# Another order of the same operations on all engines of a graph network kernel

## The chip, the cores and the metric

One core of one Trainium2 chip runs the kernel. The time is the device time of one execution in microseconds, taken as the median of 3 runs.

## The reference, cut to what matters

The input x holds 128 graphs of 128 nodes with 128 features, and adj one 128x128 matrix for each graph. Four graph layers follow each other, each added to its input and layer-normed:

```python
# 1 hyperbolic layer: x_t = artanh(|x|) x/|x| ; s = adj @ x_t ; project(tanh(|s|) s/|s|)
x = layernorm(x + L0(x, adj))
# 2 gated recurrence, 5 steps over the 0/1 adjacency A = (adj != 0)
for l in range(5):
    agg = A^T @ (h @ weight[l])
    r, z = sigmoid(i_r + h_r), sigmoid(i_z + h_z)
    n = tanh(i_n + r * h_n)
    h = (1 - z) * n + z * h
x = layernorm(x + h * mask)
# 3 d = row sums without the diagonal; D^-1/2 adj D^-1/2 @ (x @ W.T + b)
x = layernorm(x + L2(x, adj))
# 4 h = layernorm(x)*gamma+beta ; x + relu(adj @ h @ W_rel + b_rel + h @ W_root)
x = layernorm(x + L3(x, adj))
```

## The kernel before

The 128 graphs are handled in 8 batches of 16, each in 4 groups of 4 graphs (tiles of 128x512). The 5 recurrence steps of the 4 groups make 20 slots for a batch. In each slot every engine runs one group's step of the recurrence (r, the candidate n, the gate z, the aggregate of the next slot, h = z * (h_old - c) + c), and beside it stages of layer 1 of the next batch ("pre") and of layers 3 and 4 of the batch before ("post"). A table of constants says in which slot of 20 a stage runs; HEAD_ and TAIL_ constants say it for the first and the last batch, SET_ ones for the preparation of the weights. Within a slot each engine runs its operations in program order and waits on semaphores for what others make. The matmuls of the recurrence split their float32 operands into a high and a low float16 part.

Of the kernel before, what the change touches and what calls it, by code (L numbers as in the profile page):

```python
# [49 lines left out]
PRE_NORM = 2  # L50
# [20 lines left out]
ADJ_MOVE = 8  # L71
# [26 lines left out]
SET_TURN = 7  # L98
SET_LATE = 11
# [5 lines left out]
SET_END = 19  # L105

HEAD_IN = 9
HEAD_OFF = 10
HEAD_DEG = 10
HEAD_SQ = 0  # L110
# [13 lines left out]
HEAD_V_BN = 14  # L124
# [16 lines left out]
TAIL_LN3 = 4  # L141
TAIL_LN3_POW = 5
TAIL_X3 = 7
TAIL_X3T = 8
TAIL_REL = 9
TAIL_CONV = 10
TAIL_V4 = 12
TAIL_V4_BN = 12
TAIL_LN4 = 13
TAIL_LN4_POW = 14  # L150
TAIL_OUT = 14
# [9 lines left out]
def build(nc, x, adj, nodemask, weight, w_ih, w_hh, b_ih, b_hh, w2, b2, w_rel, b_rel, w_root, gamma, beta, out):  # L161
# [5 lines left out]
    with ExitStack() as ctx:  # L167
# [230 lines left out]
        def _(sp):  # L398
# [27 lines left out]
            def slot(b, t):  # L426
                for m, u in earlier(b, t, 1):
                    if u < SN:
                        split = SN * m + u + 1
                        ge(sp, hl_ready, split)  # L430
                        sp.dma_start_transpose(n_st[:, u % G].rearrange("p s c d -> p (s c) d"),
                                               hs_st[:, u % G].rearrange("p s w -> p (s w)")).then_inc(n_turned[u % G], 16)
                if t == 5 and live(b):
                    at, read = b * BG, G * b
                    ge(sp, s_mask_turned, 1)
                    ge(sp, v2_done, read)
                    sp.dma_start(mask_post[:, :], maskT[:, bass.ds(at, BG)]).then_inc(mask_in, 16)
                    for g in range(G):
                        x1_there = G * b + g + 1
                        ge(sp, x1_ready, x1_there)  # L440
                        sp.dma_start(x1_post[:, g], x1_pre[:, g]).then_inc(x1_post_in[g], 16)
# [16 lines left out]
                if ADJ_MOVE <= t < ADJ_MOVE + G and live(b):  # L458
                    g = t - ADJ_MOVE
                    read, there = G * (b - 1) + g + 1, G * b + g + 1  # L460
                    ge(sp, conv_ps, read)
                    ge(sp, adjT_ready, there)
                    sp.dma_start(adjT_post[:, g], adjT_pre[:, g]).then_inc(adjT_post_in[g], 16)
                for q, g in post(b, t, POST_OUT + 1, TAIL_OUT + 1):
                    at, rows = q * BG + C * g, G * q + g + 1
                    ge(sp, out_ready, rows)
                    dst = out[bass.ds(at, C), :, :].rearrange("c n d -> n c d")
                    sp.dma_start(dst, v4[:, g]).then_inc(out_stored[g], 16)
# [6 lines left out]
        def _(pool):  # L475
# [13 lines left out]
            def slot(b, t):  # L489
                for m, u in earlier(b, t, 1):  # L490
# [4 lines left out]
                    pool.tensor_tensor(d_s[:, u % 2], h_old[:, u % G], c_s[:, u % 2], ALU.subtract).then_inc(d_ready, 1)  # L495
                for p, g in pre(b, t, PRE_OFF, HEAD_OFF):
# [4 lines left out]
                for p, g in pre(b, t, PRE_NORM, HEAD_NORM):  # L501
                    part = slice(C * g, C * g + C)
                    ge(pool, art_max, G * p + g + 1)
                    pool.tensor_tensor(art[:, 1, part], art[:, 0, part], half16[:, 0, part], ALU.pow).then_inc(art_norm, 1)
                for q, g in post(b, t, POST_LN3_POW, TAIL_LN3_POW):
# [56 lines left out]
                for p, g in pre(b, t, PRE_BALL_NORM, HEAD_BALL_NORM):  # L562
                    part = slice(C * g, C * g + C)
                    ge(pool, ball_max, G * p + g + 1)
                    pool.tensor_tensor(ball[:, 1, part], ball[:, 0, part], half16[:, 0, part], ALU.pow)\  # L565
                        .then_inc(ball_norm, 1)
                for q, g in post(b, t, POST_LN4_POW, TAIL_LN4_POW):
# [5 lines left out]
                        .then_inc(ln4_ready, 1)  # L573
                for m, u in earlier(b, t, 1):
# [14 lines left out]
        def _(act):  # L589
# [38 lines left out]
            def slot(b, t):  # L628
# [4 lines left out]
                for p, g in pre(b, t, PRE_X1_HI, HEAD_X1_HI):  # L633
                    ge(act, x1_ready, G * p + g + 1)
                    act.activation(n_first[:, g, 0], x1_pre[:, g], ACT.Copy).then_inc(n_first_hi, 1)
                for m, u in following(b, t):
                    ge(act, agg_ps, S * m + u + 1)
                    act.activation(agg_hi[:, u % 2], p_agg[:, :], ACT.Copy).then_inc(agg_hi_ready, 1)  # L638
                for p in pre_batch(b, t, PRE_ART_LN, HEAD_ART_LN):
                    ge(act, art_step, ART_STEPS * p + 7)  # L640
                    act.activation(art[:, 11], art[:, 7], ACT.Ln).then_inc(art_ln_done, 1)
                    if p == 0:
# [4 lines left out]
                for p, g in pre(b, t, PRE_SQ, HEAD_SQ):
# [4 lines left out]
                    last.then_inc(sumsq_done, 1)  # L652
                for p, g in pre(b, t, PRE_X1, HEAD_X1):
# [3 lines left out]
                for q, g in post(b, t, POST_REL, TAIL_REL):  # L657
                    ge(act, rel_ps, G * q + g + 1)
                    ge(act, conv_ps, G * q + g - 1)
                    act.activation(rel[:, g % 2].rearrange("p c o -> p (c o)"), p_a[:, :], ACT.Copy).then_inc(rel_ready, 1)  # L660
                for p, g in pre(b, t, PRE_SUPSQ, HEAD_SUPSQ):
                    ge(act, sup_ready, G * p + g + 1)
                    ge(act, sup_sq_done, G * p + g)
                    for c in range(C):
                        last = act.activation(act_junk[:, c], v1[:, g, c], ACT.Square, accum_out=col(sup_sq, g, c))
                    last.then_inc(sup_sq_done, 1)
# [18 lines left out]
                for p, g in pre(b, t, PRE_BALL, HEAD_BALL):  # L685
                    part = slice(C * g, C * g + C)
                    ge(act, ball_norm, G * p + g + 1)
                    act.activation(ball[:, 2, part], ball[:, 1, part], ACT.Tanh).then_inc(ball_tanh, 1)
                for q, g in post(b, t, POST_Z, TAIL_Z):
                    ge(act, z_ps, G * q + g + 1)  # L690
                    ge(act, y_ps, G * q + g - 1)
                    act.activation(zT[:, g % 2], p_b[:, :], ACT.Copy).then_inc(zT_ready, 1)
                for p, g in pre(b, t, PRE_IN, HEAD_IN):
                    ge(act, adjT_ps, G * p + g + 1)
                    ge(act, adjT_post_in[g], 16 * p)
# [466 lines left out]
```

## Time and profile before

| | before |
|---|---|
| median of 3 runs | 1060.96 us (1059.24 to 1061.06) |
| profiled execution | 1059.56 us, span 1057.8 us |
| TensorE matmul busy | 963.2 us (91%) |
| ScalarE busy | 877.5 us (83%) |
| VectorE busy | 858.2 us (81%) |
| GpSimd busy | 787.0 us (74%) |
| granted TensorE clock, mean | 0.979 of full |
| chain that ended last | PE 39%, DVE 22%, POOL 19%, ACT 9%, issue 9% |

PE is TensorE's matmuls, PEld its weight loads, DVE VectorE, ACT ScalarE, POOL GpSimd, SP SyncE. L704 is line 704 of the kernel. An idle time is put down to what ended it.

### The profile page before, as it was taken

The numbers are of one execution on the slowest core, as the hardware profiler recorded it, in microseconds if no ns is written. First come the engines' busy times: TensorE is split into PE (matmuls) and PEld (weight loads), VectorE is DVE, ScalarE is ACT, GpSimd is POOL, SyncE is SP. The second block draws the span as 40 slices with busy tenths as digits, with TensorE's granted clock in tenths as the row PEclk, the third lists the DMA queues.
The fourth block names the chain that finished last, engine by engine and source line by source line (L and its number), as shares of the span: only waits on it lengthen the run. The fifth ranks groups of instructions, "written<-read, shape, count | busy, mean of one in ns | idle before, by whom it ended". The sixth has DMA issues, their size and how long they took to land.

```text
span 1057.8 us, 20798 instructions
## 1 busy us (share of the span) xinstructions
PE 963.2 (91%) x6252; PEld 604.3 (57%) x6252; DVE 858.2 (81%) x2742; ACT 877.5 (83%) x1994; POOL 787.0 (74%) x1070
## 2 busy tenths in 40 slices
PE   5498989999999989999899999999899998999955
PEld 3344645675556645576556755566455754666455
DVE  4657698888987898978988889878989789868665
ACT  7687989878998789788998789987898889976643
POOL 4755888778795897868886897958978688865472
PEclk9699999999999999999999999999999999999978
DMA  5244352324623454324523335234533332233201
GB/s 122 43 110 108 79 123 51 81 69 102 121 45 87 90 114 87 81 56 105 128 44 81 88 84 119 55 77 97 123 71 82 71 90 51 51 83 98 60 1 41
DMA packets 233534, 86.43 MB, mean 82 GB/s; under 512 B 173904, under 2 KB 225232, under 8 KB 233424
## 3 DMA queue, kind: packets, MB, share of 16 engines
q1 hardware_dynamic: 231968, 84.38, 35.8%
q8 instruction: 52, 0.85, 0.3%
q10 hardware_dynamic: 1456, 0.72, 0.3%
q14 instruction: 58, 0.48, 0.1%
HBM read 17.90 MB, written 8.39 MB: 25 GB/s over the span
## 4 chain that ended last, share of the span: by engine, by line
PE 39%; DVE 22%; POOL 19%; ACT 9%; issue 9%; DMA 1%; DVEq 0%; POOLq 0%; SPq 0%; ACTq 0%
POOL hs_st L577 5%; POOL d_s L495 5%; DVE h_st L845 3%; DVE p_z L841 3%; DVE res L901 3%; PE p_b L1065 3%; PE p_b L1066 3%; PE p_agg L1029 3%; PE p_a L1087 3%; DVE st L778 3%; POOL deg_pre L583 3%; PE p_n L1011 3%; POOL ball L565 2%; PE p_r L1015 2%; PE p_r L1012 2%
## 5 line engine op out<-in xcount | busy, mean ns | idle before, releaser
L577 POOL TENSOR_TENSOR hs_st<-h_st,hs_st 128x512 f16<-128x512 f32 x128 | 149.4, 1168 | 162.8 <-ACT hs_st L684 162.8
L831 DVE SCALAR_TENSOR_TENSOR p_n<-p_n,bias_hn,r_s 128x512 f32<-128x512 f32 x160 | 120.9, 756 | 119.4 <-ACT r_s L631 119.3
L495 POOL TENSOR_TENSOR d_s<-h_st,c_s 128x512 f32<-128x512 f32 x128 | 162.7, 1271 | 31.1 <-ACT c_s L704 31.0
L631 ACT ACTIVATE r_s<-p_r,bias_rz,down 128x512 f32<-128x512 f32 x160 | 125.0, 781 | 6.4 <-PE p_r L1015 6.3
L679 ACT ACTIVATE p_z<-p_z,bias_rz,down 128x512 f32<-128x512 f32 x160 | 119.8, 749 | 10.3 <-PE p_z L1015 9.0
L704 ACT ACTIVATE c_s<-p_n,bi,down 128x512 f32<-128x512 f32 x160 | 124.0, 775 | 0.3 <-PE p_n L1015 0.3
L684 ACT ACTIVATE hs_st<-h_st 128x512 f16<-128x512 f32 x128 | 80.2, 626 | 49.7 <-DVE h_st L845 49.5
L841 DVE TENSOR_TENSOR p_z<-p_z,d_s 128x512 f32<-128x512 f32 x160 | 110.5, 691 | 6.0 <-POOL d_s L495 4.8
L845 DVE TENSOR_TENSOR h_st<-p_z,c_s 128x512 f32<-128x512 f32 x160 | 110.6, 691 | 5.5
L835 DVE TENSOR_TENSOR agg_lo<-p_agg,agg_hi 128x512 f16<-128x512 f32 x160 | 109.2, 683 | 3.7 <-ACT agg_hi L638 1.6
L624 ACT ACTIVATE res<-res,ln 128x128 f32<-128x128 f32 x256 | 105.4, 493 | 6.6 <-POOL ln L539 4.9
L638 ACT ACTIVATE agg_hi<-p_agg 128x512 f16<-128x512 f32 x160 | 96.4, 603 | 16.7 <-PE p_agg L1029 16.5
L1011 PE MATMUL p_n<-agg_hi,v_hi 128*128 128x512 f16 x160 | 61.3, 383 | 33.5 <-DVE p_n L831 33.1
L1029 PEld LDWEIGHTS p_agg<-linked,n_st 128*128 128x128 f16 x1024 | 67.7, 98 | 32.9 <-DMA n_st<-hs_st 3.4
L1029 PE MATMUL p_agg<-linked,n_st 128*128 128x128 f16 x1024 | 78.1, 219 | 2.0 <-DMA n_st<-hs_st 2.0
L1011 PE MATMUL p_r<-agg_hi,v_hi 128*128 128x512 f16 x160 | 60.6, 379 | 0.0
L1012 PE MATMUL p_r<-agg_hi,v_lo 128*128 128x512 f16 x160 | 60.6, 379 | 0.0
L1015 PE MATMUL p_r<-agg_lo,v_hi 128*128 128x512 f16 x160 | 60.6, 379 | 0.0
L1011 PE MATMUL p_z<-agg_hi,v_hi 128*128 128x512 f16 x160 | 60.6, 379 | 0.0
L1012 PE MATMUL p_z<-agg_hi,v_lo 128*128 128x512 f16 x160 | 60.6, 379 | 0.0
L1015 PE MATMUL p_z<-agg_lo,v_hi 128*128 128x512 f16 x160 | 60.6, 379 | 0.0
L1012 PE MATMUL p_n<-agg_hi,v_lo 128*128 128x512 f16 x160 | 60.6, 379 | 0.0
(207 smaller groups left out, 2901.4 us busy)
## 6 DMA issues: line engine op xcount, KB each, us to landing
x_in<-in_x_dram SPq DMA_DIRECT2D x32, 256.0 KB, 3.4
adj_in<-in_adj_dram SPq DMA_DIRECT2D x32, 256.0 KB, 2.9
x_post<-x_pre SPq DMA_DIRECT2D x32, 256.0 KB, 2.5
adjT_post<-adjT_pre SPq DMA_DIRECT2D x32, 256.0 KB, 2.5
out_dram<-v SPq DMA_DIRECT2D x32, 256.0 KB, 2.5
n_st<-hs_st SPq DMA_TRANSPOSE x128, 3.1
hs_first<-n_first SPq DMA_TRANSPOSE x32, 3.6
res<-in_L_gnn_weight_dram ACTq DMA_DIRECT2D x1, 320.0 KB, 5.7
```

Of the source, the lines that this page charges most:

```text
L495: pool.tensor_tensor(d_s[:, u % 2], h_old[:, u % G], c_s[:, u % 2], ALU.subtract).then_inc(d_ready, 1)
L577: pool.tensor_tensor(hs_st[:, u % G, 1], h_st[:, u % G], hs_st[:, u % G, 0], ALU.subtract)\
L631: act.activation(r_s[:, t % 2], p_r[:, :], ACT.Sigmoid, bias=bias_rz[:, 0:1], scale=down[:, 0:1])\
L679: act.activation(p_zg[t % 2][:, :], p_zg[t % 2][:, :], ACT.Sigmoid, bias=bias_rz[:, 1:2], scale=down[:, 1:2]).then_inc(z_ready, 1)
L704: act.activation(c_s[:, u % 2], p_n[u % 2][:, :], ACT.Tanh, bias=bi[:, 2:3], scale=down[:, 2:3])\
L831: dve.scalar_tensor_tensor(out=p_n[t % 2][:, :], in0=p_n[t % 2][:, :], scalar=bias_hn[:, 0:1], in1=r_s[:, t % 2], op0=ALU.add, op1=ALU.mul ...
L841: dve.tensor_tensor(p_zg[u % 2][:, :], p_zg[u % 2][:, :], d_s[:, u % 2], ALU.mult).then_inc(zd_done, 1)
L845: dve.tensor_tensor(h_st[:, u % G], p_zg[u % 2][:, :], c_s[:, u % 2], ALU.add).then_inc(h_done, 1)
L1011: pe.matmul(bank[:, :], hi, xh, start=start, stop=False, skip_group_check=onto)
L1012: pe.matmul(bank[:, :], lo, xh, start=False, stop=False, skip_group_check=onto)
L1015: return pe.matmul(bank[:, :], hi, xl, start=False, stop=stop, skip_group_check=onto)
L1029: last = pe.matmul(p_agg[:, P * c:P * c + P], n_old[:, g, part, c], linked[:, g, P * c:P * c + P], start=(part == 0), stop=(part == 1))
```

## The change

Every operation, its operands and its waits stay; what changes is in which order an engine runs them within a slot, and in which slot some stages run. Constants that changed:

```diff
-PRE_NORM = 2
+PRE_NORM = 3
-ADJ_MOVE = 8
+ADJ_MOVE = 9
-SET_TURN, SET_LATE, SET_END = 7, 11, 19
+SET_TURN, SET_LATE, SET_END = 8, 12, 20
-HEAD_IN, HEAD_OFF, HEAD_DEG, HEAD_SQ, HEAD_NORM, HEAD_ART_SERIES = 9, 10, 10, 0, 1, 5
+HEAD_IN, HEAD_OFF, HEAD_DEG, HEAD_SQ, HEAD_NORM, HEAD_ART_SERIES = 8, 9, 9, 1, 3, 6
-HEAD_V_BN, HEAD_X1T, HEAD_PAIR, HEAD_DINV = 14, 18, 14, 11
+HEAD_V_BN, HEAD_X1T, HEAD_PAIR, HEAD_DINV = 13, 19, 15, 12
-TAIL_LN3, TAIL_LN3_POW, TAIL_X3, TAIL_X3T, TAIL_REL, TAIL_CONV = 4, 5, 7, 8, 9, 10
+TAIL_LN3, TAIL_LN3_POW, TAIL_X3, TAIL_X3T, TAIL_REL, TAIL_CONV = 5, 6, 8, 9, 10, 11
-TAIL_V4, TAIL_V4_BN, TAIL_LN4, TAIL_LN4_POW, TAIL_OUT = 12, 12, 13, 14, 14
+TAIL_V4, TAIL_V4_BN, TAIL_LN4, TAIL_LN4_POW, TAIL_OUT = 19, 19, 20, 22, 21
```

The order of the blocks in a slot, by engine (names of the stages as in the constants; the recurrence's own operations in small letters):

```diff
 PE
-r n agg CONV z(u) X1T V2 REL Z MM z(v) n(v) IN Y X3T
+r n agg z(u) MM V2 CONV X1T Z REL z(v) n(v) IN Y X3T
 DVE
-LN4 BALL_END BALL_MAX ART_END DEG p_n agg_lo p_z h OUT ART_SERIES V4 V2 V V4_BN Y LN2 V2_BN NORM_MAX V_BN LN Y_BN deg_move LN3 linked
+LN4 linked BALL_END BALL_MAX p_n agg_lo p_z h NORM_MAX Y Y_BN OUT V2 ART_SERIES V4 LN2 LN3 V V2_BN V_BN DEG LN V4_BN ART_END deg_move
 ACT
-r_s X1_HI agg_hi ART_LN CONV SQ X1 REL SUPSQ X2 X3 MM z hs BALL Z IN X1T c_s X3T
+r_s ART_LN agg_hi X1_HI SUPSQ MM CONV REL SQ X3 X1 X2 z hs X3T X1T c_s IN Z BALL
 POOL
-d_s OFF NORM LN3 LN2 XT X1_LO LN BALL_NORM LN4 hs_lo DINV
+NORM d_s XT OFF LN3 X1_LO LN2 LN LN4 BALL_NORM hs_lo DINV
 SP
-n_turned x1_post+mask PAIR load_adj load_x ADJ_MOVE store
+ADJ_MOVE PAIR load_adj n_turned store x1_post+mask load_x
```

## Rows read from the trace of the kernel before

**Rows 1.** Busy time of each engine (instructions), clock and DMA, 440 to 560 us.

```profile
440.00:560.00 120.00, 114.27 (x759) 72.33 (x760) 103.58 (x329) 105.01 (x243) 95.56 (x130) 1.00 0.39 88
```

**Rows 2.** Waits, 200 to 920 us: total, times, longest.

```profile
PEld p_n L1011 <- DVE p_n L831: 46.1, 48, 1.8
...
POOL d_s L495 <- ACT c_s L704: 21.0, 18, 2.5
...
ACT ball L688 <- POOL ball L565: 5.9, 12, 0.5
```

**Rows 3.** Timeline of 537 to 550 us: start, duration, engine, line, operation.

```profile
541.42 0.59 ACT L692 ACTIVATE zT<-p_b 128x512 f32<-128x512 f32 x1
...
541.89 0.78 ACT L704 ACTIVATE c_s<-p_n,bi,down 128x512 f32<-128x512 f32 x1
...
542.56 0.79 ACT L631 ACTIVATE r_s<-p_r,bias_rz,down 128x512 f32<-128x512 f32 x1
```

More of the change, by code:

```diff
@@ L96 @@
 N_LEAD = 0
-SET_TURN = 7
-SET_LATE = 11
+SET_TURN = 8
+SET_LATE = 12
 SET_ROWS = 10
@@ L104 @@
 SET_FOLDED = 18
[L105 to L110, printed above, removed]
+SET_END = 20
+HEAD_IN = 8
+HEAD_OFF = 9
+HEAD_DEG = 9
+HEAD_SQ = 1
 HEAD_NORM_MAX = 0
-HEAD_NORM = 1
-HEAD_ART_SERIES = 5
+HEAD_NORM = 3
+HEAD_ART_SERIES = 6
 HEAD_ART_LN = 9
@@ L129 @@
 HEAD_X1_LO = 17
-HEAD_X1T = 18
-HEAD_PAIR = 14
-HEAD_DINV = 11
+HEAD_X1T = 19
+HEAD_PAIR = 15
+HEAD_DINV = 12
 TAIL_V2 = -2
@@ L140 @@
 TAIL_Y_BN = 4
[L141 to L151, printed above, removed]
+TAIL_LN3 = 5
+TAIL_LN3_POW = 6
+TAIL_X3 = 8
+TAIL_X3T = 9
+TAIL_REL = 10
+TAIL_CONV = 11
+TAIL_V4 = 19
+TAIL_V4_BN = 19
+TAIL_LN4 = 20
+TAIL_LN4_POW = 22
+TAIL_OUT = 21
 ART_STEPS = 18
@@ L426, in slot @@
             def slot(b, t):
[L427 to L441, printed above, removed]
+                if ADJ_MOVE <= t < ADJ_MOVE + G and live(b):
+                    g = t - ADJ_MOVE
+                    read, there = G * (b - 1) + g + 1, G * b + g + 1
+                    ge(sp, conv_ps, read)
+                    ge(sp, adjT_ready, there)
+                    sp.dma_start(adjT_post[:, g], adjT_pre[:, g]).then_inc(adjT_post_in[g], 16)
                 for p, g in pre(b, t, PRE_PAIR, HEAD_PAIR):
@@ L452, in slot @@
                         load_adj(at, g)
+                for m, u in earlier(b, t, 1):
+                    if u < SN:
+                        split = SN * m + u + 1
+                        ge(sp, hl_ready, split)
+                        sp.dma_start_transpose(n_st[:, u % G].rearrange("p s c d -> p (s c) d"),
+                                               hs_st[:, u % G].rearrange("p s w -> p (s w)")).then_inc(n_turned[u % G], 16)
+                for q, g in post(b, t, POST_OUT + 1, TAIL_OUT + 1):
+                    at, rows = q * BG + C * g, G * q + g + 1
+                    ge(sp, out_ready, rows)
+                    dst = out[bass.ds(at, C), :, :].rearrange("c n d -> n c d")
+                    sp.dma_start(dst, v4[:, g]).then_inc(out_stored[g], 16)
+                if t == 5 and live(b):
+                    at, read = b * BG, G * b
+                    ge(sp, s_mask_turned, 1)
+                    ge(sp, v2_done, read)
+                    sp.dma_start(mask_post[:, :], maskT[:, bass.ds(at, BG)]).then_inc(mask_in, 16)
+                    for g in range(G):
+                        x1_there = G * b + g + 1
+                        ge(sp, x1_ready, x1_there)
+                        sp.dma_start(x1_post[:, g], x1_pre[:, g]).then_inc(x1_post_in[g], 16)
                 if t >= S - G - 1 and t < S - 1 and live(b + 2):
@@ L457, in slot @@
                     load_x(at, g)
[L458 to L468, printed above, removed]
             run(slot)
@@ L489, in slot @@
             def slot(b, t):
+                for p, g in pre(b, t, PRE_NORM, HEAD_NORM):
+                    part = slice(C * g, C * g + C)
+                    ge(pool, art_max, G * p + g + 1)
+                    pool.tensor_tensor(art[:, 1, part], art[:, 0, part], half16[:, 0, part], ALU.pow).then_inc(art_norm, 1)
                 for m, u in earlier(b, t, 1):
@@ L495, in slot @@
                     pool.tensor_tensor(d_s[:, u % 2], h_old[:, u % G], c_s[:, u % 2], ALU.subtract).then_inc(d_ready, 1)
+                for p, g in pre(b, t, PRE_XT, HEAD_XT):
+                    ge(pool, art_step, ART_STEPS * (p + 1))
+                    ge(pool, sup_ps, G * p + g - 1)
+                    pool.tensor_tensor(x_tan[:, g % 2], x_in[:, g], columns(tan_scale, g), ALU.mult)\
+                        .then_inc(x_tan_ready, 1)
                 for p, g in pre(b, t, PRE_OFF, HEAD_OFF):
@@ L521, in slot @@
                         .then_inc(ln3_back, 1)
+                for p, g in pre(b, t, PRE_X1_LO, HEAD_X1_LO):
+                    ge(pool, n_first_hi, G * p + g + 1)
+                    pool.tensor_tensor(n_first[:, g, 1], x1_pre[:, g], n_first[:, g, 0], ALU.subtract)\
+                        .then_inc(n_first_lo, 1)
                 for q, g in post(b, t, POST_LN2_POW, TAIL_LN2_POW):
@@ L561, in slot @@
                         .then_inc(ln1_ready, 1)
[L562 to L566, printed above, removed]
                 for q, g in post(b, t, POST_LN4_POW, TAIL_LN4_POW):
@@ L573, in slot @@
                         .then_inc(ln4_ready, 1)
+                for p, g in pre(b, t, PRE_BALL_NORM, HEAD_BALL_NORM):
+                    part = slice(C * g, C * g + C)
+                    ge(pool, ball_max, G * p + g + 1)
+                    pool.tensor_tensor(ball[:, 1, part], ball[:, 0, part], half16[:, 0, part], ALU.pow)\
+                        .then_inc(ball_norm, 1)
                 for m, u in earlier(b, t, 1):
@@ L632, in slot @@
                         .then_inc(r_ready, 1)
[L633 to L638, printed above, removed]
                 for p in pre_batch(b, t, PRE_ART_LN, HEAD_ART_LN):
@@ L643, in slot @@
                         act.activation(act_junk[:, 0, 0:1], half16[:, 0, 0:1], ACT.Tanh)
+                for m, u in following(b, t):
+                    ge(act, agg_ps, S * m + u + 1)
+                    act.activation(agg_hi[:, u % 2], p_agg[:, :], ACT.Copy).then_inc(agg_hi_ready, 1)
+                for p, g in pre(b, t, PRE_X1_HI, HEAD_X1_HI):
+                    ge(act, x1_ready, G * p + g + 1)
+                    act.activation(n_first[:, g, 0], x1_pre[:, g], ACT.Copy).then_inc(n_first_hi, 1)
+                for p, g in pre(b, t, PRE_SUPSQ, HEAD_SUPSQ):
+                    ge(act, sup_ready, G * p + g + 1)
+                    ge(act, sup_sq_done, G * p + g)
+                    for c in range(C):
+                        last = act.activation(act_junk[:, c], v1[:, g, c], ACT.Square, accum_out=col(sup_sq, g, c))
+                    last.then_inc(sup_sq_done, 1)
+                for p, g in pre(b, t, PRE_MM, HEAD_MM):
+                    ge(act, sup_ps, G * p + g + 1)
+                    act.activation(v1[:, g], p_a[:, :].rearrange("p (c d) -> p c d", c=C), ACT.Copy)\
+                        .then_inc(sup_ready, 1)
                 for q, g in post(b, t, POST_CONV, TAIL_CONV):
@@ L646, in slot @@
                     act.activation(p_b[:, :], p_b[:, :], ACT.Relu).then_inc(relu_ready, 1)
+                for q, g in post(b, t, POST_REL, TAIL_REL):
+                    ge(act, rel_ps, G * q + g + 1)
+                    ge(act, conv_ps, G * q + g - 1)
+                    act.activation(rel[:, g % 2].rearrange("p c o -> p (c o)"), p_a[:, :], ACT.Copy).then_inc(rel_ready, 1)
                 for p, g in pre(b, t, PRE_SQ, HEAD_SQ):
@@ L652, in slot @@
                     last.then_inc(sumsq_done, 1)
+                for q, g in post(b, t, POST_X3, TAIL_X3):
+                    ge(act, ln3_ready, G * q + g + 1)
+                    apply(res, res, ln3, g, x3_ready)
                 for p, g in pre(b, t, PRE_X1, HEAD_X1):
@@ L656, in slot @@
                     apply(x1_pre, v1, ln1, g, x1_ready)
[L657 to L666, printed above, removed]
                 for q, g in post(b, t, POST_X2, TAIL_X2):
@@ L684, in slot @@
                         act.activation(hs_st[:, u % G, 0], h_st[:, u % G], ACT.Copy).then_inc(hh_ready, 1)
[L685 to L695, printed above, removed]
-                    act.activation(adjT_pre[:, g].rearrange("p c i -> p (c i)"), p_a[:, :], ACT.Copy)\
-                        .then_inc(adjT_ready, 1)
+                for q, g in post(b, t, POST_X3T, TAIL_X3T):
+                    ge(act, x3T_ps, G * q + g + 1)
+                    ge(act, conv_ps, G * q + g - 1)
+                    act.activation(x3T[:, g % 2], p_a[:, :], ACT.Copy, bias=1.0).then_inc(x3T_ready, 1)
                 for p, g in pre(b, t, PRE_X1T, HEAD_X1T):
@@ L705, in slot @@
                         .then_inc(cand_ready, 1)
-                for q, g in post(b, t, POST_X3T, TAIL_X3T):
-                    ge(act, x3T_ps, G * q + g + 1)
-                    ge(act, conv_ps, G * q + g - 1)
-                    act.activation(x3T[:, g % 2], p_a[:, :], ACT.Copy, bias=1.0).then_inc(x3T_ready, 1)
+                for p, g in pre(b, t, PRE_IN, HEAD_IN):
+                    ge(act, adjT_ps, G * p + g + 1)
+                    ge(act, adjT_post_in[g], 16 * p)
+                    act.activation(adjT_pre[:, g].rearrange("p c i -> p (c i)"), p_a[:, :], ACT.Copy)\
+                        .then_inc(adjT_ready, 1)
+                for q, g in post(b, t, POST_Z, TAIL_Z):
+                    ge(act, z_ps, G * q + g + 1)
+                    ge(act, y_ps, G * q + g - 1)
+                    act.activation(zT[:, g % 2], p_b[:, :], ACT.Copy).then_inc(zT_ready, 1)
+                for p, g in pre(b, t, PRE_BALL, HEAD_BALL):
+                    part = slice(C * g, C * g + C)
+                    ge(act, ball_norm, G * p + g + 1)
+                    act.activation(ball[:, 2, part], ball[:, 1, part], ACT.Tanh).then_inc(ball_tanh, 1)
             run(slot, setup)
@@ L797, in slot @@
                     aggregate_stats(dve, st4, mv4, G * q + g, g, st4_done, out_ready, mv4_ready)
+                if t >= S - G and live(b + 1):
+                    g = t - (S - G)
+                    ge(dve, agg_ps, S * b + t + 1)
+                    ge(dve, adj_loaded[g], 16 * (b + 2))
+                    dve.tensor_scalar(linked[:, g], adj_in[:, g].rearrange("p c j -> p (c j)"), 0.0, None,
+                                      ALU.not_equal).then_inc(linked_ready, 1)
                 for p, g in pre(b, t, PRE_BALL_END, HEAD_BALL_END):
@@ L845, in slot @@
                     dve.tensor_tensor(h_st[:, u % G], p_zg[u % 2][:, :], c_s[:, u % 2], ALU.add).then_inc(h_done, 1)
+                for p, g in pre(b, t, PRE_NORM_MAX, HEAD_NORM_MAX):
+                    part = slice(C * g, C * g + C)
+                    ge(dve, sumsq_done, G * p + g + 1)
+                    dve.tensor_scalar(art[:, 0, part], sumsq[:, part], TINY_SQ, None, ALU.max).then_inc(art_max, 1)
+                for q, g in post(b, t, POST_Y, TAIL_Y):
+                    ge(dve, y_ps, G * q + g + 1)
+                    for c in range(C):
+                        last = dve.scalar_tensor_tensor(out=res[:, g, c], in0=res[:, g, c],
+                                                        scalar=col(degree_post, g, c), in1=p_a[:, P * c:P * c + P],
+                                                        op0=ALU.mult, op1=ALU.add)
+                    last.then_inc(v3_done, 1)
+                for q, g in post(b, t, POST_Y_BN, TAIL_Y_BN):
+                    bn(res, g, st3, st3_done, v3_done, G * q + g + 1)
                 for q, g in post(b, t, POST_OUT, TAIL_OUT):
@@ L851, in slot @@
                     last.then_inc(out_ready, 1)
+                for q, g in post(b, t, POST_V2, TAIL_V2):
+                    ge(dve, hT_ps, G * q + g + 1)
+                    ge(dve, mask_in, 16 * (q + 1))
+                    ge(dve, x1_post_in[g], 16 * (q + 1))
+                    for c in range(C):
+                        last = dve.scalar_tensor_tensor(out=res[:, g, c], in0=p_b[:, P * c:P * c + P],
+                                                        scalar=col(mask_post, g, c), in1=x1_post[:, g, c],
+                                                        op0=ALU.mult, op1=ALU.add)
+                    last.then_inc(v2_done, 1)
                 for p in pre_batch(b, t, PRE_ART_SERIES, HEAD_ART_SERIES):
@@ L880, in slot @@
                     last.then_inc(v4_done, 1)
-                for q, g in post(b, t, POST_V2, TAIL_V2):
-                    ge(dve, hT_ps, G * q + g + 1)
-                    ge(dve, mask_in, 16 * (q + 1))
-                    ge(dve, x1_post_in[g], 16 * (q + 1))
-                    for c in range(C):
-                        last = dve.scalar_tensor_tensor(out=res[:, g, c], in0=p_b[:, P * c:P * c + P],
-                                                        scalar=col(mask_post, g, c), in1=x1_post[:, g, c],
-                                                        op0=ALU.mult, op1=ALU.add)
-                    last.then_inc(v2_done, 1)
@@ L890, in slot @@
-                for p, g in pre(b, t, PRE_V, HEAD_V):
-                    ge(dve, ball_step, BALL_STEPS * (G * p + g + 1))
-                    for c in range(C):
-                        last = dve.scalar_tensor_tensor(out=v1[:, g, c], in0=v1[:, g, c], scalar=col(ball[:, 3], g, c),
-                                                        in1=x_in[:, g, c], op0=ALU.mult, op1=ALU.add)
-                    last.then_inc(v1_done, 1)
-                for q, g in post(b, t, POST_V4_BN, TAIL_V4_BN):
-                    bn(v4, g, st4, st4_done, v4_done, G * q + g + 1)
@@ L898, in slot @@
-                for q, g in post(b, t, POST_Y, TAIL_Y):
-                    ge(dve, y_ps, G * q + g + 1)
-                    for c in range(C):
-                        last = dve.scalar_tensor_tensor(out=res[:, g, c], in0=res[:, g, c],
-                                                        scalar=col(degree_post, g, c), in1=p_a[:, P * c:P * c + P],
-                                                        op0=ALU.mult, op1=ALU.add)
-                    last.then_inc(v3_done, 1)
                 for q, g in post(b, t, POST_LN2, TAIL_LN2):
@@ L906, in slot @@
                     aggregate_stats(dve, st2, mv2, G * q + g, g, st2_done, x2_ready, mv2_ready)
-                for q, g in post(b, t, POST_V2_BN, TAIL_V2_BN):
-                    bn(res, g, st2, st2_done, v2_done, G * q + g + 1)
-                for p, g in pre(b, t, PRE_NORM_MAX, HEAD_NORM_MAX):
-                    part = slice(C * g, C * g + C)
-                    ge(dve, sumsq_done, G * p + g + 1)
-                    dve.tensor_scalar(art[:, 0, part], sumsq[:, part], TINY_SQ, None, ALU.max).then_inc(art_max, 1)
@@ L935, in slot @@
                                              in1=mv3[:, part, 1], op0=ALU.mult, op1=ALU.add).then_inc(ln3_step, 1)
-                if t >= S - G and live(b + 1):
-                    g = t - (S - G)
-                    ge(dve, agg_ps, S * b + t + 1)
-                    ge(dve, adj_loaded[g], 16 * (b + 2))
-                    dve.tensor_scalar(linked[:, g], adj_in[:, g].rearrange("p c j -> p (c j)"), 0.0, None,
-                                      ALU.not_equal).then_inc(linked_ready, 1)
+                for p, g in pre(b, t, PRE_V, HEAD_V):
+                    ge(dve, ball_step, BALL_STEPS * (G * p + g + 1))
+                    for c in range(C):
+                        last = dve.scalar_tensor_tensor(out=v1[:, g, c], in0=v1[:, g, c], scalar=col(ball[:, 3], g, c),
+                                                        in1=x_in[:, g, c], op0=ALU.mult, op1=ALU.add)
+                    last.then_inc(v1_done, 1)
@@ new lines, in slot @@
+                for q, g in post(b, t, POST_V2_BN, TAIL_V2_BN):
+                    bn(res, g, st2, st2_done, v2_done, G * q + g + 1)
+                for p, g in pre(b, t, PRE_V_BN, HEAD_V_BN):
+                    bn(v1, g, st1, st1_done, v1_done, G * p + g + 1)
+                for p, g in pre(b, t, PRE_DEG, HEAD_DEG):
+                    if g == 0:
+                        ge(dve, deg_moved, p)
+                    ge(dve, adj_off_done, G * p + g + 1)
+                    dve.tensor_reduce(degree[:, C * g:C * g + C], adj_off[:, g % 2], AX.X, ALU.add)\
+                        .then_inc(degree_done, 1)
@@ new lines, in slot @@
+                for p, g in pre(b, t, PRE_LN, HEAD_LN):
+                    aggregate_stats(dve, st1, mv1, G * p + g, g, st1_done, x1_ready, mv1_ready)
+                for q, g in post(b, t, POST_V4_BN, TAIL_V4_BN):
+                    bn(v4, g, st4, st4_done, v4_done, G * q + g + 1)
+                for p in pre_batch(b, t, PRE_ART_END, HEAD_ART_END):
+                    k0, ts, tt = art_steps(p)
+                    ge(dve, art_ln_done, p + 1)
+                    ge(dve, art_step, k0 + 14)
+                    dve.scalar_tensor_tensor(out=art[:, 5], in0=art[:, 11], scalar=0.5, in1=art[:, 6],
+                                             op0=ALU.mult, op1=ALU.mult).then_inc(art_step, 1)
+                    tt(art[:, 9], art[:, 9], art[:, 5], 15, ALU.subtract)
+                    tt(art[:, 9], art[:, 9], art[:, 10], 16, ALU.mult)
+                    tt(tan_scale[:, :], art[:, 9], art[:, 5], 17, ALU.add)
@@ L943, in _ @@
+                if t == DEG_MOVE and live(b):
+                    ge(dve, dinv_pre_done, G * (b + 1))
+                    ge(dve, v3_done, G * b)
+                    ge(dve, ln3_step, LN3_STEPS * G * b)
+                    ge(dve, ln2_ready, G * b)
+                    dve.tensor_copy(deg_post[:, :, :], deg_pre[:, :, :]).then_inc(deg_moved, 1)
             run(slot, setup)
@@ L1058, in slot @@
                     aggregate(m, u)
+                for m, u in ahead(b, t, Z_LEAD):
+                    hh, hl = state_pair(m, u)
+                    ge(pe, h_done, S * m + u - 1)
+                    split3(p_zg[u % 2], u_hi[:, 1], u_lo[:, 1], hh, hl, True, False)
+                for p, g in pre(b, t, PRE_MM, HEAD_MM):
+                    ge(pe, x_tan_ready, G * p + g + 1)
+                    ge(pe, adjT_ready, G * p + g + 1)
+                    claim("a")
+                    for c in range(C):
+                        last = pe.matmul(p_a[:, P * c:P * c + P], adjT_pre[:, g, c], x_tan[:, g % 2, c],
+                                         start=True, stop=True)
+                    last.then_inc(sup_ps, 1)
+                    read_by("a", sup_ready, G * p + g + 1)
+                for q, g in post(b, t, POST_V2, TAIL_V2):
+                    ge(pe, h_done, S * q + S - G + g + 1)
+                    claim("b")
+                    turn(p_b, lambda c: h_st[:, g, P * c:P * c + P], C).then_inc(hT_ps, 1)
+                    read_by("b", v2_done, G * q + g + 1)
                 for q, g in post(b, t, POST_CONV, TAIL_CONV):
@@ L1068, in slot @@
                     read_by("b", v4_done, G * q + g + 1)
-                for m, u in ahead(b, t, Z_LEAD):
-                    hh, hl = state_pair(m, u)
-                    ge(pe, h_done, S * m + u - 1)
-                    split3(p_zg[u % 2], u_hi[:, 1], u_lo[:, 1], hh, hl, True, False)
                 for p, g in pre(b, t, PRE_X1T, HEAD_X1T):
@@ L1077, in slot @@
                     read_by("a", h_first_ready, G * p + g + 1)
-                for q, g in post(b, t, POST_V2, TAIL_V2):
-                    ge(pe, h_done, S * q + S - G + g + 1)
+                for q, g in post(b, t, POST_Z, TAIL_Z):
+                    ge(pe, x2_ready, G * q + g + 1)
+                    ge(pe, adjT_post_in[g], 16 * (q + 1))
                     claim("b")
-                    turn(p_b, lambda c: h_st[:, g, P * c:P * c + P], C).then_inc(hT_ps, 1)
-                    read_by("b", v2_done, G * q + g + 1)
+                    for c in range(C):
+                        last = pe.matmul(p_b[:, P * c:P * c + P], res[:, g, c], adjT_post[:, g, c], start=True, stop=True)
+                    last.then_inc(z_ps, 1)
+                    read_by("b", zT_ready, G * q + g + 1)
                 for q, g in post(b, t, POST_REL, TAIL_REL):
```

66 lines of the change are left out of this document (1 added, 65 removed).

## The prediction

> In the middle of the run a batch of 20 slots takes about 120 us, and in 120 us of it TensorE is busy for 114.3, ScalarE for 105, VectorE for 104 and GpSimd for 96 [rows 1]. So the kernel is bound by TensorE with short stalls where the other engines hand the state round the recurrence. Nothing is added or removed: the same operations run in another order within a slot, and in the steady part only the norm's power on GpSimd and the copy of the transposed adjacency move by one slot. The busy time stays, and only stalls can go. At most 120 - 114.3 = 5.7 us a batch are there to be won.
>
> The move that touches the recurrence is on ScalarE: the tanh c_s now stands ahead of the copies zT and adjT and of the small tanh of the ball, which stood before it. In the profiled slot zT took 0.59 us straight ahead of c_s [rows 3]. GpSimd waited 21.0 us for c_s over six batches, and ScalarE waited 5.9 us ahead of the ball's tanh [rows 2]; that is 3.5 and 1.0 us a batch. But zT now stands between c_s and the next r_s, and where ScalarE has no gap it only changes places; TensorE's wait for p_n (46.1 us in the weight-load rows [rows 2]) hangs on r_s. I take about a tenth of the 3.5 + 1.0 us as gained: 0.45 x 8 batches = 3.6 us. Against it stands the Ln, now ahead of agg_hi once a batch: I put 0.15 us a batch on it, 1.2 us. The head and the tail keep nearly all their chains; I give them nothing. Sum: 1060.96 - 3.6 + 1.2 = about 1058.5 us.
>
> The strongest way to slower: the norm's power now stands before d_s on GpSimd, in slots that also hold the powers of the third layer norm, and zT delays r_s; with 1 us of it exposed in each batch and none of the gain the kernel takes 1069 us.
>
> I predict 1058.5 us, range 1048 to 1068. Chances: faster by over 0.2% 0.43, within 0.2% 0.26, slower by over 0.2% 0.31.

## The result, and the profile after

The changed kernel takes 1064.95 us (median of 6 runs, 1064.25 to 1066.43). The kernel before took 1060.88 us beside it. The ratio is 1.0046, with a 95% interval of 1.0035 to 1.0057: slower by 4.1 us.

| | before | after |
|---|---|---|
| median | 1060.88 us | 1064.95 us |
| profiled execution, its span | 1059.56, 1057.8 us | 1065.27, 1063.5 us |
| TensorE matmul busy | 963.2 us | 962.8 us |
| ScalarE busy | 877.5 us | 877.6 us |
| VectorE busy | 858.2 us | 843.3 us |
| GpSimd busy | 787.0 us | 785.0 us |
| first r_s | 52.9 us | 51.6 us |
| batch 0 (first r_s to that of the next batch) | 103.7 us | 111.2 us |
| batches 1 to 6 together | 737.1 us | 736.7 us |
| from the first r_s of batch 7 to the end | 164.1 us | 164.0 us |

The last four rows add up to the difference of the two spans: -1.3 + 7.5 - 0.4 - 0.1 = 5.7 us. In this profile the loss is all in the first batch. The parts of batch 0 come from the starts of r_s in neighbouring slots, before and after:

| slot of batch 0 | before | after |
|---|---|---|
| 0 | 4.65 | 6.03 |
| 2 | 4.79 | 5.27 |
| 3 | 4.78 | 5.15 |
| 4, 5, 6 | 4.79, 4.78, 4.79 | 5.64, 5.62, 5.63 |
| 15 | 6.39 | 5.78 |
| 17, 18, 19 | 5.00, 5.00, 5.01 | 7.29, 5.87, 5.20 |

In slot 0 TensorE was still at 1.2 GHz until 53.4 us, where the kernel before was at full from 50.8 us, and the slot gives back what the earlier start of the head had won. The other batches are a little shorter, 122.3 us for 122.8, in four of the six. Batch 1 took 124.0 us, with a fall of the clock in its slot 6, and batch 3 took 123.4, where one instruction (linked, below) took 1.20 us instead of 0.40 in slot 18. The row of the same stretch as [rows 1], with the same columns, shows that no engine has more to do:

```profile
440.00:560.00 120.00, 112.89 (x752) 71.23 (x751) 100.94 (x326) 104.54 (x241) 94.42 (x129) 1.00 0.41 89
```

The waits of 200 to 920 us, to be read with [rows 2]:

```profile
PEld p_n L1011 <- DVE p_n L823: 36.3, 42, 2.1
...
POOL d_s L499 <- ACT c_s L695: 21.2, 18, 2.2
...
DVE p_z L833 <- POOL d_s L499: 10.8, 28, 0.6
```

GpSimd waits as long for c_s as before (21.2 for 21.0 us). TensorE waits less for p_n. VectorE's wait for d_s is 10.8 us, where it was 3.9 us before.

The timeline of ScalarE shows the new order, c_s ahead of zT, beside [rows 3]:

```profile
548.68 0.78 ACT L695 ACTIVATE c_s<-p_n,bi,down 128x512 f32<-128x512 f32 x1
549.35 0.60 ACT L705 ACTIVATE zT<-p_b 128x512 f32<-128x512 f32 x1
549.82 0.79 ACT L631 ACTIVATE r_s<-p_r,bias_rz,down 128x512 f32<-128x512 f32 x1
```

c_s, zT and r_s still run back to back: they only changed places.

Some names for what follows. hs_st is the state in its high half (made by ScalarE) and low half (by GpSimd), and d_s is h_old - c. art is layer 1's artanh scale, with the norm's power on GpSimd. ball is the scale of layer 1's projection, and v the sum that it multiplies. linked is VectorE's test adj != 0, and n_first the first state of the next batch in two halves.

Slots 3 to 6 of batch 0. First GpSimd and VectorE of the kernel before, in the timeline (start, duration, engine, line, operation, idle before):

```profile
76.72 1.16 POOL L577 TENSOR_TENSOR hs_st<-h_st,hs_st 128x512 f16<-128x512 f32 x1 [1.44 <-ACT hs_st L684]
77.83 1.27 POOL L495 TENSOR_TENSOR d_s<-h_st,c_s 128x512 f32<-128x512 f32 x1
79.06 1.01 POOL L504 TENSOR_TENSOR art<-art,half 128x4 f32<-128x4 f32 x1
...
79.34 0.69 DVE L841 TENSOR_TENSOR p_z<-p_z,d_s 128x512 f32<-128x512 f32 x1
80.07 0.69 DVE L845 TENSOR_TENSOR h_st<-p_z,c_s 128x512 f32<-128x512 f32 x1
```

Then the same of the changed kernel:

```profile
78.48 1.15 POOL L577 TENSOR_TENSOR hs_st<-h_st,hs_st 128x512 f16<-128x512 f32 x1 [2.27 <-ACT hs_st L684]
79.59 1.00 POOL L493 TENSOR_TENSOR art<-art,half 128x4 f32<-128x4 f32 x1
80.57 1.26 POOL L499 TENSOR_TENSOR d_s<-h_st,c_s 128x512 f32<-128x512 f32 x1
...
81.94 0.70 DVE L833 TENSOR_TENSOR p_z<-p_z,d_s 128x512 f32<-128x512 f32 x1 [0.75 <-POOL d_s L499]
82.67 0.69 DVE L837 TENSOR_TENSOR h_st<-p_z,c_s 128x512 f32<-128x512 f32 x1
```

The norm's power (art, 1.0 us) stands between the low half of the last state and d_s. VectorE now sits idle for 0.75 us until d_s is there. h comes late, ScalarE makes the high half of h late, and GpSimd waits 2.27 us for it, where it waited 1.44. So GpSimd's idle time grows: it is not short of time, its one late result goes round a ring.

Slot 17 of batch 0. VectorE and GpSimd of the kernel before, with a matmul of TensorE behind them:

```profile
142.06 0.40 DVE L941 TENSOR_SCALAR linked<-adj_in 128x512 f16<-128x512 f32 x1
142.37 0.17 DVE L803 RECIPROCAL ball<-ball 128x4 f32<-128x4 f32 x1
142.65 0.16 DVE L807 SCALAR_TENSOR_TENSOR ball<-ball 128x4 f32<-128x4 f32 x1
142.75 0.76 DVE L831 SCALAR_TENSOR_TENSOR p_n<-p_n,bias_hn,r_s 128x512 f32<-128x512 f32 x1
...
142.87 1.26 POOL L495 TENSOR_TENSOR d_s<-h_st,c_s 128x512 f32<-128x512 f32 x1
...
143.57 0.39 PE L1011 MATMUL p_n<-agg_hi,v_hi 128*128 128x512 f16 x1 [1.31 <-DVE p_n L831]
```

and the same of the changed kernel:

```profile
145.75 0.43 DVE L803 TENSOR_SCALAR linked<-adj_in 128x512 f16<-128x512 f32 x1 [0.16 <-issue]
146.09 0.17 DVE L810 RECIPROCAL ball<-ball 128x4 f32<-128x4 f32 x1
146.37 1.23 DVE L814 SCALAR_TENSOR_TENSOR ball<-ball 128x4 f32<-128x4 f32 x1
147.52 0.75 DVE L823 SCALAR_TENSOR_TENSOR p_n<-p_n,bias_hn,r_s 128x512 f32<-128x512 f32 x1
...
150.10 2.14 DVE L910 SCALAR_TENSOR_TENSOR v<-v,ball,x_in 128x128 f32<-128x128 f32 x4
...
146.31 1.26 POOL L499 TENSOR_TENSOR d_s<-h_st,c_s 128x512 f32<-128x512 f32 x1
...
150.18 1.38 POOL L499 TENSOR_TENSOR d_s<-h_st,c_s 128x512 f32<-128x512 f32 x1
...
148.32 0.39 PE L1011 MATMUL p_n<-agg_hi,v_hi 128*128 128x512 f16 x1 [2.32 <-DVE p_n L823]
```

The same instruction on 128x4 numbers takes 0.16 us when it starts before d_s and 1.23 us when it starts 0.06 us after it: it ends with d_s, at 147.6 us. p_n waits behind it, and TensorE waits 2.32 us for p_n, where it waited 1.31. The next d_s meets four instructions of v, which then take 2.14 us for the 1.13 of before.

TensorE's clock falls behind such a wait. The windows of the changed kernel (columns as in [rows 1]):

```profile
145.00:149.10 4.10, 1.78 (x11) 0.79 (x10) 3.70 (x11) 3.90 (x9) 4.10 (x7) 0.99 0.63 122
149.10:152.50 3.40, 3.40 (x10) 1.21 (x8) 3.33 (x8) 1.54 (x2) 2.39 (x3) 0.51 0.74 170
...
203.70:207.10 3.40, 3.40 (x11) 1.66 (x12) 1.39 (x10) 1.27 (x2) 2.14 (x3) 0.51 0.64 176
```

It is at half, 1.2 GHz, for 3.4 us at 149.1 us, and again at 203.7 us behind an idle time of 2.02 us. The second is in slot 6 of batch 1. There, too, the norm's power stands ahead of d_s, VectorE waits for d_s, and TensorE waits longer than in the kernel before (its line first):

```profile
197.91 0.63 PE L950 MATMUL p_a<-ident,res 128*128 128x128 f32 x4 [1.33 <-DVE res L901]
...
201.02 0.70 DVE L833 TENSOR_TENSOR p_z<-p_z,d_s 128x512 f32<-128x512 f32 x1 [0.60 <-POOL d_s L499]
...
203.62 1.08 PE L950 MATMUL p_a<-ident,res 128*128 128x128 f32 x4 [2.02 <-DVE res L845]
```

### The profile page after: what moved, and what is told of

Its sections match the earlier page's. It is cut to its first block, busy times and chain, and to the rows that moved or that the text cites. A ratio compares the mean times of both kernels' runs of the same rounds, so it can differ in the third digit from the quotient of the medians.

```text
span 1063.5 us, 20798 instructions
## 1 busy us (share of the span) xinstructions
PE 962.8 (91%) x6252; PEld 605.7 (57%) x6252; DVE 843.3 (79%) x2742; ACT 877.6 (83%) x1994; POOL 785.0 (74%) x1070
## 4 chain that ended last, share of the span: by engine, by line
POOL 38%; DVE 20%; PE 19%; ACT 11%; issue 11%; DMA 1%; POOLq 0%; DVEq 0%; SPq 0%; ACTq 0%
POOL d_s L499 10%; POOL hs_st L577 7%; DVE p_z L833 3%; POOL art L493 3%; POOL deg_pre L583 2%; DVE p_n L823 2%; POOL ball L572 2%; POOL ln L538 2%; DVE v L891 2%; DVE h_st L837 2%; DVE st L778 2%; ACT c_s L695 2%; DVE agg_lo L827 2%; PE p_r L1011 2%; PE p_r L1012 1%
```

## The experiments

Where a kernel is told as undoing a move, the rest stays as in the kernel it starts from. The kernel before, timed beside them, took 1060.22 us for experiments 1 to 4, 1059.81 for 5 and 6, and 1059.96 for 7 and 8.

**1. The changed kernel, norm's power behind d_s again.**

```diff
 # GpSimd
-NORM d_s XT OFF ...
+d_s NORM XT OFF ...
```

> The changed kernel with one block put back: on GpSimd the norm's power (art) runs behind d_s again. Theory A: ahead of d_s it makes GpSimd's own ring in the first batch (low half of h, power, d_s, then h on VectorE) longer than the slot, 0.84 us in each of slots 4 to 6 and part of slots 2 and 3; put back, these slots take 4.8 us again, batch 0 is 3 us shorter, and the kernel takes about 1061.8 us, 0.1% over the kernel before. Theory B: the first batch is late because the constants of the head put the turning of x1 and the preparation elsewhere; then the kernel stays at 1064 to 1065 us. Theory C: the loss is that of the two stretches at the lower clock alone, at 149 and 204 us; then it moves with them and the slots 2 to 6 stay at 5.2 to 5.6 us.

Measured: 1062.01 us, ratio 1.0016 [1.0008, 1.0025]. Slots 3 to 6 of batch 0 take 4.79, 4.78, 4.79 and 4.79 us, batch 0 takes 108.3 us. The ring is cut, as the timeline of GpSimd shows:

```profile
77.49 1.16 POOL L577 TENSOR_TENSOR hs_st<-h_st,hs_st 128x512 f16<-128x512 f32 x1 [1.44 <-ACT hs_st L684]
78.61 1.26 POOL L495 TENSOR_TENSOR d_s<-h_st,c_s 128x512 f32<-128x512 f32 x1
79.83 1.00 POOL L499 TENSOR_TENSOR art<-art,half 128x4 f32<-128x4 f32 x1
```

The clock still falls, at 146.0 us, and slot 17 takes 7.59 us. So theory A holds for 2.9 us of the loss (1064.95 - 1062.01), and 1.8 us are left over the kernel before. Theory C falls, as slots 3 to 6 went back while the clock still fell. In the later batches slots 4 and 5 lose 0.3 us together again. In slot 6 TensorE's wait is back at 1.33 us, from 1.99 to 2.02, and the clock stays at full there.

**2. The kernel before, norm's power ahead of d_s.**

```diff
 # GpSimd
-d_s OFF NORM LN3 ...
+NORM d_s OFF LN3 ...
```

> The kernel before with one block moved: the norm's power on GpSimd ahead of d_s, its slot unchanged. Theory A: the first batch loses 0.8 us in each of the slots that hold both, 3 to 3.5 us, and the kernel takes about 1064.3 us. Theories B and C: no difference, 1061 us.

Measured: 1063.15 us, ratio 1.0028 [1.0017, 1.0039], 2.9 us over before. Slots 3 to 5 of batch 0 take 5.62 or 5.63 us, slot 2 takes 5.15. So this one move costs 2.9 us without any other. In the later batches slots 4 and 5 win 0.3 us together and slot 6 gives it back (7.85 us for 7.54).

**3. The kernel before, c_s ahead of the ball's tanh, zT and adjT.**

```diff
 # ScalarE
-z hs BALL Z IN X1T c_s X3T
+z hs X1T c_s IN Z BALL X3T
```

> The kernel before with one move on ScalarE: the tanh c_s ahead of the small tanh of the ball and of the copies zT and adjT. What the prediction took for the gain: 3.6 us off, 1057.3 us. Rival: the 0.6 us that slot 15 gains is given back in slots 18 and 19, where VectorE sets the pace, and the kernel stays within 1 us of 1060.9; the batches 1 to 6 then take 122.3 to 122.9 us.

Measured: 1070.34 us, ratio 1.0095 [1.0081, 1.0109], 10.1 us slower: both the forecast and the rival are wrong. Slot 15 wins 0.6 us in each batch, but from batch 0 to 6 slot 18 takes 6.29 us for 5.01 and slot 19 takes 5.70 for 5.00. VectorE and GpSimd in slot 18 of batch 2, in the timeline:

```profile
397.43 1.38 DVE L941 TENSOR_SCALAR linked<-adj_in 128x512 f16<-128x512 f32 x1
398.73 0.75 DVE L831 SCALAR_TENSOR_TENSOR p_n<-p_n,bias_hn,r_s 128x512 f32<-128x512 f32 x1
...
397.37 1.16 POOL L548 TENSOR_TENSOR n_first<-x_pre,n_first 128x512 f16<-128x512 f32 x1
```

In the kernel before the same two start together, and GpSimd's is the one that is drawn out:

```profile
393.70 0.40 DVE L941 TENSOR_SCALAR linked<-adj_in 128x512 f16<-128x512 f32 x1
...
393.70 1.41 POOL L548 TENSOR_TENSOR n_first<-x_pre,n_first 128x512 f16<-128x512 f32 x1
```

With the early c_s, 14 of the 32 instructions linked take over 0.8 us, two in each of seven batches; before, none does. GpSimd's wait for c_s, which the move was to shorten, grew from 21.0 to 27.6 us between 200 and 920 us. That the longer linked makes slots 18 and 19 longer is read from the timeline; no kernel took the meeting away from this order.

**4. The changed kernel with the old constants of the head.**

```diff
-SET_TURN, HEAD_IN, HEAD_NORM, HEAD_V_BN, HEAD_X1T = 8, 8, 3, 13, 19
+SET_TURN, HEAD_IN, HEAD_NORM, HEAD_V_BN, HEAD_X1T = 7, 9, 1, 14, 18
 # and all other HEAD_ and SET_ constants
```

> The changed kernel with the constants of the head and of the preparation of the weights (HEAD_ and SET_) put back to those of before, everything else as changed. Theory A: the slots 3 to 6 of batch 0 still take 5.6 us, and the kernel 1064 to 1065.5 us. Theory B: batch 0 takes 104 us again and the kernel about 1060 us.

Measured: 1065.17 us, ratio 1.0048 [1.0034, 1.0062], as the changed kernel. Slots 3 to 6 of batch 0 take 5.62 or 5.63 us. Slot 2 is back at 4.79 (it had held one more copy to h_first), and slot 0 at 4.64, but the first r_s starts at 53.2 us. Theory B falls; in this order the head's moves are worth nothing in sum.

**5. The changed kernel, the ball's tanh ahead of c_s again.**

```diff
 # ScalarE
-z hs X3T X1T c_s IN Z BALL
+z hs X3T X1T BALL c_s IN Z
```

> The changed kernel with one move on ScalarE undone: the small tanh of the ball stands ahead of c_s again, zT and adjT stay behind it. Theory: c_s ahead of the ball's tanh wins 0.6 us in slot 15, and then r_s, d_s and n_first run early against VectorE, whose instructions meet them; slots 17 to 19 lose 3.4 us in batch 0 and 0.8 us in each other batch. Undone, slot 15 takes 6.4 us, slots 17 to 19 take 5.0 each in every batch, the clock does not fall at 149 us, batch 0 takes 108.4 us and the others 122.1, and the kernel takes about 1061 us. Rival: the stall in slot 17 of batch 0 comes from the order on VectorE (linked at the head of the slot); then that slot still takes over 7 us and the kernel 1064 us or more.

Measured: 1063.98 us, ratio 1.0034 [1.0021, 1.0048], 3 us more than expected. Slot 15 takes 6.4 us and slot 18 of the later batches 5.00, but they cancel: five of the batches 1 to 6 take 122.3 us as in the changed kernel, and the sixth 124.3, with a fall of the clock in slot 6. TensorE still waits 2.31 us in slot 17 of batch 0, and slots 17 to 19 there take 17.5 us for 15.0. The theory falls for batch 0. The rival had the kernel right (1064 us) and the slot not: slot 17 takes 5.41 us and slot 18 6.61, where over 7 was named for slot 17. In this profile the clock does not fall in that stretch:

```profile
149.10:152.50 3.40, 3.40 (x26) 2.15 (x25) 3.33 (x8) 2.78 (x6) 2.20 (x3) 1.00 0.78 183
```

so these 2.5 us are lost without it.

**6. The changed kernel, norm's power behind d_s and the ball's tanh ahead of c_s again.**

> The changed kernel with both moves undone: on GpSimd the norm's power behind d_s, on ScalarE the ball's tanh ahead of c_s. If these two hold the whole loss, batch 0 takes about 105.5 us and the kernel about 1059.5 us, not over the 1060.2 of the kernel before; if a third cause of size is left (DVE, TensorE or the moved constants), it stays at 1061 us or more.

Measured: 1062.13 us, ratio 1.0020 [1.0011, 1.0029], the same as experiment 1. Slots 17 to 19 of batch 0 take 17.8 us. A second cause of about 2 us is left, which neither of the two moves holds.

**7. The changed kernel, norm's power behind d_s and linked at the end of VectorE's slot.**

```diff
 # GpSimd
-NORM d_s XT OFF ...
+d_s NORM XT OFF ...
 # VectorE
-LN4 linked BALL_END ... ART_END deg_move
+LN4 BALL_END ... ART_END deg_move linked
```

> The changed kernel with the norm's power behind d_s again and, on VectorE, linked at the end of the slot again. Theory: linked at the head of slot 17 starts 0.2 us late in batch 0, so that the ball's instruction behind it meets d_s; put back, slot 17 of batch 0 takes 5.0 us, the clock does not fall there, slots 17 to 19 of batch 0 take 15.8 us as in the other batches, and the kernel takes about 1060 us. Rival: the meeting comes from another part of the order (GpSimd's n_first ahead of the layer norm, ScalarE's order); then slot 17 of batch 0 stays over 7 us and the kernel at 1062 us.

Measured: 1059.43 us, ratio 0.9998 [0.9989, 1.0007]. Nothing is left of the loss. linked was put back together with the norm's power only, so its share in the changed kernel is the step from 1.8 us over the kernel before (experiment 1) to 0.5 us under it. VectorE and GpSimd in slot 17 of batch 0:

```profile
142.12 0.16 DVE L807 SCALAR_TENSOR_TENSOR ball<-ball 128x4 f32<-128x4 f32 x1
142.22 0.76 DVE L816 SCALAR_TENSOR_TENSOR p_n<-p_n,bias_hn,r_s 128x512 f32<-128x512 f32 x1
...
142.33 1.27 POOL L495 TENSOR_TENSOR d_s<-h_st,c_s 128x512 f32<-128x512 f32 x1
```

Slot 17 takes 5.00 us, and the clock stays at full from 50.3 to 1009.2 us. Slots 17 to 19 take 16.3 us, 0.5 more than expected, and batch 0 takes 104.8. The first r_s starts at 51.9 us and slot 0 takes 4.65 us.

**8. The kernel before, linked at the head of VectorE's slot.**

```diff
 # VectorE
-LN4 BALL_END ... deg_move LN3 linked
+LN4 linked BALL_END ... deg_move LN3
```

> The kernel before with one move on VectorE: linked at the head of the slot. Theory: slot 17 of batch 0 takes over 7 us, with a fall of the clock behind it, and the kernel 2 to 2.5 us more than before, about 1062.3 us. Rival: slot 17 stays at 5.0 us and the kernel within 0.7 us of before.

Measured: 1064.44 us, ratio 1.0043 [1.0031, 1.0056], 4.5 us slower, twice what was expected. The same meeting stands there, and v, beside the next d_s and the next n_first, is drawn out to 3.07 us (VectorE and GpSimd in the timeline):

```profile
142.16 0.43 DVE L803 TENSOR_SCALAR linked<-adj_in 128x512 f16<-128x512 f32 x1 [0.16 <-issue]
142.50 0.17 DVE L810 RECIPROCAL ball<-ball 128x4 f32<-128x4 f32 x1
142.79 1.23 DVE L814 SCALAR_TENSOR_TENSOR ball<-ball 128x4 f32<-128x4 f32 x1
...
146.52 3.07 DVE L900 SCALAR_TENSOR_TENSOR v<-v,ball,x_in 128x128 f32<-128x128 f32 x4
...
142.73 1.26 POOL L495 TENSOR_TENSOR d_s<-h_st,c_s 128x512 f32<-128x512 f32 x1
```

Batch 0 takes 107.5 us for 103.7. Slots 17, 18 and 19 take 5.43, 7.30 and 5.69 us there instead of 7 us in slot 17, and the clock does not fall. TensorE's wait in slot 17 is 2.31 us. Why linked starts 0.2 us later at the head of this slot, behind the idle time that the profile calls issue, was not found.

## Why the prediction was wrong

**The outcome and its causes.** (A batch has 20 slots, one step of the recurrence of one group in each; r_s is ScalarE's first operation in a slot.) Forecast was 1058.5 us and faster; measured were 1064.95 us for 1060.88, slower by 4.1 us. The step that failed is the gain: the early tanh c_s was put at 3.6 us won, but made alone it cost 10.1 us, and in the full change no gain from it is left. The loss comes from two moves that the sum held no term for. One is the norm's power, a GpSimd instruction of 1.0 us, now ahead of GpSimd's subtraction d_s. The other is linked, VectorE's test adj != 0, now at the head of VectorE's slot. With the norm's power put back behind d_s the changed kernel took 1062.01 us, which is 2.9 us less. With linked also put back to the end of VectorE's slot it took 1059.43 us beside 1059.96 of the kernel before (ratio 0.9998), and nothing was left. Each move alone in the old order made that slower: 1063.15 us beside 1060.22 for the first and 1064.44 beside 1059.96 for the second. These two prices add up to 7.4 us and the loss is 4.1, so a price depends on the order around it; what in the rest of the change gives the difference back was not split up.

**"A batch takes 120 us, and only stalls can go."** That nothing was added held: TensorE's matmuls are busy for 962.8 us, for 963.2 before. A batch takes 122.8 us by the starts of r_s, not 120, but that did no harm. The step was wrong in its bounds: it counted stalls that could go and none that could come, and it read the middle of the run only. The batches 1 to 6 did win 0.4 us together (736.7 for 737.1). The first batch lost 7.5 us (111.2 for 103.7), and the head won 1.3.

**"c_s ahead of zT, adjT and the ball's tanh wins 3.6 us."** This failed, in sign. Made alone in the old order, this move cost 10.1 us (1070.34 us for 1060.22). It did win in one place: slot 15 of each batch fell from 6.4 to 5.8 us. But ScalarE and GpSimd then ran ahead of VectorE, and GpSimd's subtraction n_first (the low half of the next batch's first state) now started 0.06 us before VectorE's linked, where both had started together. linked took 1.2 to 1.4 us instead of 0.4 in 14 of 32 cases, ahead of VectorE's p_n, for which TensorE waits, and slots 18 and 19 grew by 2.0 us together. The wait that was to shrink, GpSimd's for c_s between 200 and 920 us, grew from 21.0 to 27.6 us. In the full change, with the other orders around it, that wait is 21.2 us, and only 2 of the 32 instructions linked are drawn out, to 0.94 and 1.20 us. With the ball's tanh alone put back into it the later batches took 122.3 us, the same, and the kernel 1063.98. c_s behind the copies zT and adjT alone was not tried there.

The estimate of 0.45 us won in each batch does agree with the later batches, which take 122.3 us for 122.8 where nothing disturbs them. That is luck. Slot 15 wins 0.6 us there, and slots 18 and 19 lose 0.8. What is won stands in slots 4 and 5 (0.3 us, by the norm's power ahead of d_s), 10 and 11 (0.2 us) and 0 (0.15 us); which moves win the last two was not tried.

**"The Ln ahead of agg_hi costs 1.2 us."** Not seen: slot 8, which holds it, takes 8.97 us in the later batches before and after.

**The way to slower, named with 1069 us.** The place was right: the norm's power ahead of d_s. The mechanism and the price were not. The sentence put 1 us on each batch, in slots that also hold the powers of the third layer norm. In slots 4 and 5 of the later batches the move won 0.3 us: in the old order small VectorE instructions of that norm met d_s and took 0.82 to 1.22 us for 0.16. They met it 17 times in slots 4 to 6, never in the changed kernel, and 17 times again with the power put back. (Made alone in the old order, the move gave the 0.3 us back in slot 6.) The loss came in the first batch, where no work of a batch before fills the slot. There a slot takes only 4.8 us, and the ring of low half, d_s, h and high half is nearly as long as the slot. One microsecond in that ring, less some slack, made slots 4 to 6 of batch 0 0.84 us longer each; with the power put back they took 4.78 or 4.79 us again. Alone in the old order the move cost 2.9 us, not 8.

**"The head and the tail keep their chains; I give them nothing."** The tail held (164.0 for 164.1 us from the first r_s of batch 7). The head started the recurrence 1.3 us earlier, but slot 0 gave 1.4 us back. With the constants of the head put back the kernel took 1065.17 us, as with them. So a term of zero was right for both, and for the head that hangs on the clock: in the kernel with the power and linked put back TensorE was at full from 50.3 us instead of 53.4, and slot 0 took 4.65 us behind a start that was 1.0 us earlier.

**What was missing altogether.** VectorE and GpSimd keep each other off, and the sum had no term for it. In slot 17 of batch 0 linked at its new place starts 0.2 us late, and a VectorE instruction on 128x4 numbers behind it (ball, two SBUF inputs) starts 0.06 us after d_s. It takes 1.23 us for 0.16, p_n comes late, and TensorE waits 2.32 us for 1.31. The Trainium skill, "SBUF — State Buffer", section "Who interferes with whom", says that a VectorE instruction with two SBUF inputs contends with a GpSimd instruction that reads SBUF, and that one in a two-port mode does too, where the one that issues first has the shared pair of ports for its whole length. The trace agrees: ball has two SBUF inputs and ended with d_s. Where linked and n_first started together, at 393.70 us, linked took its 0.40 us and GpSimd's took 1.41 for 1.16. Why linked starts late at that place stays open; with it back at the end of the slot ball took 0.16 us and slot 17 5.00 us.

**The clock.** In the profile TensorE's clock fell from 2.4 to 1.2 GHz for 3.4 us at 149.1 and at 203.7 us, behind idle times of 2.32 and 2.02 us. It is not the main cause. With the ball's tanh put back it stayed at full in the first of these stretches (granted 1.00 from 145.0 to 152.5 us), and slots 17 to 19 still took 17.5 us for 15.0. It does add: slot 6 of batch 1, which holds the second fall, took 9.21 us, and slot 6 of batches 2 to 5 took 7.54 with the same idle time. The changed kernel waits 1.99 to 2.02 us there in each of batches 1 to 5, where the old one waits 1.33 in batch 1, so it is more often exposed. This wait, too, is the norm's power ahead of d_s: with the power put back it was 1.33 us again. The six runs of the changed kernel show the size. Three had a mean granted clock of 0.971 to 0.973 and took 1065.27 to 1066.43 us, the profiled one among them; three had 0.978 or 0.979 and took 1064.25 to 1064.64 us, still over 3 us more than before.

**The range.** 1048 to 1068 us held the time, but the way was wrong. The chances did not lean far enough to slower: they gave it 0.31.

## What to carry to other kernels

When operations are only reordered, look at the slots that have the least work, such as the first batch before the pipeline is full: a filler put ahead of the instruction that passes a ring on costs nearly its whole length there (0.84 of 1.0 us), though it is free where the slot is full. Then list which VectorE instructions will start within a GpSimd one. A small instruction that starts a few tenths of a microsecond later than before can take as long as the GpSimd instruction beside it, so a stall taken away at one place can bring a larger one three slots on, and the gain must be judged over the whole period.

## What the runs showed of the hardware that was not expected

- The price of a meeting depends on who starts first. ball (128x4) took 0.16 us when it began 0.22 us before d_s and 1.23 us when it began 0.06 us after. The 17 small instructions of the third layer norm that met d_s in the kernel before began 0.06 to 0.47 us after it, and each ended within 0.03 us of its end. linked took 1.38 us when it began 0.06 us after n_first and 0.40 us when they began together; GpSimd then lost only about 0.25 us (1.41 for 1.16).
- Four instructions of v on 128x128 took 1.13 us alone, 2.14 us beside d_s, which itself grew only from 1.26 to 1.38 us, and 3.07 us beside d_s and n_first.
- TensorE's clock fell behind idle times of 2.02 and 2.32 us, and stayed at full behind 1.99 us in later batches of the same run and behind 2.31 us in another kernel, so equal slots of one run took 7.54 and 9.21 us.
- VectorE's busy time fell by 15 us (858.2 to 843.3) while the kernel became slower: drawn-out instructions count as busy, and the changed kernel has fewer of them in the later batches, so less busy time did not mean a shorter chain.
